# First-layer experts multiplied in float32 instead of in three parts, with the calls of a turn reordered

### Which function is being tuned?

```python
xn = _layernorm(x)
s = attention(xn, Wq, Wk, Wv, Wu, bu)      # 16 heads of 8 channels, softmax over 256 keys
for l in range(2):                          # two expert layers, 8 experts each, top 2 of 8
    logits = einsum('bsh,eh->bse', y, router_w[l]) + router_b[l]
    topk_idx = top_k(softmax(logits), 2)[1]
    out = zeros_like(y)
    for e in range(8):
        mask = (topk_idx == e).any(axis=-1)
        out = out + where(mask[..., None], einsum('bsh,dh->bsd', y, expert_w[l, e]) + expert_b[l, e], 0.0)
    y = out                                 # y is xn before layer 0
x = x + s * silu(y)
...                                         # the second block: a memory network and 16 routed experts of width 64
```

### What was edited?

For layer 0 each expert is one float32 product with the weights as loaded, in place of three fp32r products; the high and low weight tiles and their making are gone. GpSimd masks the float32 tokens `xnT2` (two experts in one instruction) instead of the high and low parts (one expert in each instruction), and both layers share one tile `xm`. The high and low parts of the tokens stay for the queries and keys. The calls in `turn` are reordered on TensorE, ScalarE, VectorE and GpSimd: TensorE's turn now starts where the turn before had reached `turn_output`, the score steps 0 and 1 stand between and behind the `weigh` calls, and `project_v` comes one sequence earlier and last. In the drain the calls that the new turn already contains are dropped.

```diff
@@ -171,11 +171,8 @@
         wk_hi, wk_lo = sb0("wk_hi", [P, NJ, P], F32R), sb0("wk_lo", [P, NJ, P], F32R)
         masks = sb0("masks", [P, 2, NMB, E0, S])
         mneg = sb0("mneg", [P, TT, NJ, P], F32R)
-        we_hi = sb0("we_hi", [P, E0, P], F32R)
-        we_lo = sb0("we_lo", [P, E0, P], F32R)
         xhl = sb0("xhl", [P, NXB, 2, S], F32R)
-        xm0 = sb0("xm0", [P, 2, 2, 2, S], F32R)
-        xm1 = sb0("xm1", [P, 2, 2, S])
+        xm = sb0("xm", [P, 2, 2, 2, S])
         xnT2 = sb0("xnT2", [P, NXB, S])
         yT = sb0("yT", [P, 2, S])
         mask0 = sb0("mask0", [P, 2, TT, 2 * E0])
@@ -194,7 +191,7 @@
         consts_in, weights_in, experts_in, vec_in = sem("consts_in"), sem("weights_in"), sem("experts_in"), sem("vec_in")
         late_in, x_in = sem("late_in"), [sem(f"x_in{q}") for q in range(4)]
         zeroed, forward_in = sem("zeroed"), sem("forward_in")
-        rep_split, exp_split = sem("rep_split"), sem("exp_split")
+        rep_split = sem("rep_split")
         dve_setup = sem("dve_setup")
         stats_ready, first_normed, rest_normed = sem("stats_ready"), sem("first_normed"), sem("rest_normed")
         early_normed, late_normed = sem("early_normed"), sem("late_normed")
@@ -588,24 +585,19 @@
                     if not here(n):
                         return
                     q = n % NMB
+                    src = yT[:, n % 2, :] if l else xnT2[:, n % NXB, :]
                     if c == 0:
                         pool.wait_ge(rows_in[l][q], 16 * (n // NMB + 1))
                         if l:
                             pool.wait_ge(yT_ready.sem, yT_ready.now(n))
                         else:
-                            pool.wait_ge(x_split.sem, x_split.now(n))
+                            pool.wait_ge(xnT_ready.sem, xnT_ready.now(n))
                     if c >= 2:
                         pool.wait_ge(chunk_used[l].sem, chunk_used[l].now(n, c - 1))
                     else:
                         pool.wait_ge(moe_made[l].sem, moe_made[l].now(n - 1))
-                    if l:
-                        pool.tensor_tensor(xm1[:, c % 2, :, :], masks[:, l, q, 2 * c:2 * c + 2, :],
-                                           yT[:, n % 2, :].unsqueeze(1).to_broadcast([P, 2, S]), ALU.mult).then_inc(chosen_x[l].sem, 1)
-                        return
-                    for e2 in range(2):
-                        ins = pool.tensor_tensor(xm0[:, c % 2, e2, :, :], xhl[:, n % NXB, :, :].bitcast(F32),
-                                                 masks[:, l, q, 2 * c + e2, :].unsqueeze(1).to_broadcast([P, 2, S]), ALU.mult)
-                    ins.then_inc(chosen_x[l].sem, 1)
+                    pool.tensor_tensor(xm[:, l, c % 2, :, :], masks[:, l, q, 2 * c:2 * c + 2, :],
+                                       src.unsqueeze(1).to_broadcast([P, 2, S]), ALU.mult).then_inc(chosen_x[l].sem, 1)
 
                 def split(f):
 
@@ -624,16 +616,16 @@
 
                 def turn(i):
                     n, o, e, a, b = i - 2, i - 1, i, i + 1, i + 2
-                    choose_tokens(o, 1, 2)
                     choose_tokens(o, 1, 3)
                     split(b)
                     choose_tokens(a, 0, 0)
+                    choose_tokens(a, 0, 1)
                     update(n)
-                    choose_tokens(a, 0, 1)
                     choose_tokens(a, 0, 2)
                     choose_tokens(a, 0, 3)
                     choose_tokens(e, 1, 0)
                     choose_tokens(e, 1, 1)
+                    choose_tokens(e, 1, 2)
 
 
                 def weigh_projections(f):
@@ -687,11 +679,7 @@
                 z = B - 1
                 for i in TURNS[:TURNS.index(B - 1)]:
                     turn(i)
-                    if i == TURNS[2]:
-                        pool.wait_ge(exp_split, 1)
-                        pool.tensor_tensor(we_lo[:, :, :], wT[:, T_EXP:T_EXP + E0, :], we_hi[:, :, :].bitcast(F32), ALU.subtract).then_inc(exp_split, 1)
-
-                choose_tokens(z - 1, 1, 2)
+
                 choose_tokens(z - 1, 1, 3)
                 update(z - 2)
                 choose_tokens(z, 1, 0)
@@ -866,19 +854,13 @@
                             pe.wait_ge(gT_ready.sem, gT_ready.now(n - 2))
                         pe.wait_ge(maskT_ready[l].sem, maskT_ready[l].now(n))
                         if n == 0 and l == 0:
-                            pe.wait_ge(exp_split, 2)
+                            pe.wait_ge(experts_in, 16)
                             pe.wait_ge(setup_made, 3)
                         nc.tensor.matmul(pb[:, 0:S], exp_bs[:, l, :], maskT0[:, l, n % 2, :], start=True, stop=False)
                     pe.wait_ge(chosen_x[l].sem, chosen_x[l].now(n, c + 1))
                     for e2 in range(2):
-                        end = c == NCH - 1 and e2 == 1
-                        if l == 0:
-                            nc.tensor.matmul(pb[:, 0:S], we_hi[:, 2 * c + e2, :], xm0[:, c % 2, e2, 0, :], start=False, stop=False)
-                            nc.tensor.matmul(pb[:, 0:S], we_hi[:, 2 * c + e2, :], xm0[:, c % 2, e2, 1, :], start=False, stop=False)
-                            last = nc.tensor.matmul(pb[:, 0:S], we_lo[:, 2 * c + e2, :], xm0[:, c % 2, e2, 0, :], start=False, stop=end)
-                        else:
-                            last = nc.tensor.matmul(pb[:, 0:S], wT[:, T_EXP + E0 + 2 * c + e2, :], xm1[:, c % 2, e2, :],
-                                                    start=False, stop=end)
+                        last = nc.tensor.matmul(pb[:, 0:S], wT[:, T_EXP + E0 * l + 2 * c + e2, :], xm[:, l, c % 2, e2, :],
+                                                start=False, stop=(c == NCH - 1 and e2 == 1))
                     last.then_inc((chunk_used if c < NCH - 1 else moe_made)[l].sem, 1)
 
                 def route_again(a):
@@ -923,38 +905,38 @@
 
                 def turn(i):
                     o, e, a, b, f = i - 1, i, i + 1, i + 2, i + 3
-                    mask_turn(e, 1)
-                    both_scores(e, o, 5, True, False)
-                    experts(o, 1, 2)
-                    project_k(a, 6)
-                    experts(o, 1, 3)
-                    turn_maxima(e, 0)
-                    weigh(o, 0)
-                    both_scores(e, o, 6, False, True)
-                    weigh(o, 1)
-                    both_scores(e, o, 7, False, False)
-                    project_v(b)
-                    weigh(o, 2)
-                    weigh(o, 3)
-                    both_scores(a, e, 0, False, False)
+                    turn_output(o)
+                    both_scores(a, e, 2, False, False)
                     experts(a, 0, 0)
                     mask_turn(b, 0)
-                    both_scores(a, e, 1, False, False)
                     experts(a, 0, 1)
                     turn_maxima(e, 1)
-                    both_scores(a, e, 2, False, False)
-                    turn_output(o)
                     both_scores(a, e, 3, False, False)
                     experts(a, 0, 2)
                     experts(a, 0, 3)
                     both_scores(a, e, 4, False, False)
-                    turn_tokens(f)
                     route_again(a)
                     turn_attention(o)
                     project_q(b, 5)
+                    turn_tokens(f)
                     experts(e, 1, 0)
                     experts(e, 1, 1)
                     unify(o)
+                    both_scores(a, e, 5, True, False)
+                    mask_turn(a, 1)
+                    experts(e, 1, 2)
+                    project_k(b, 6)
+                    experts(e, 1, 3)
+                    turn_maxima(a, 0)
+                    weigh(e, 0)
+                    both_scores(a, e, 6, False, True)
+                    weigh(e, 1)
+                    both_scores(a, e, 7, False, False)
+                    weigh(e, 2)
+                    both_scores(b, a, 0, False, False)
+                    weigh(e, 3)
+                    both_scores(b, a, 1, False, False)
+                    project_v(f)
 
 
 
@@ -1242,19 +1224,6 @@
                 for i in TURNS[:TURNS.index(B - 1)]:
                     turn(i)
 
-                mask_turn(z, 1)
-                both_scores(z, z - 1, 5, False, False)
-                experts(z - 1, 1, 2)
-                experts(z - 1, 1, 3)
-                turn_maxima(z, 0)
-                weigh(z - 1, 0)
-                both_scores(z, z - 1, 6, False, False)
-                weigh(z - 1, 1)
-                both_scores(z, z - 1, 7, False, False)
-                weigh(z - 1, 2)
-                weigh(z - 1, 3)
-                both_scores(B, z, 0, False, False)
-                both_scores(B, z, 1, False, False)
                 turn_output(z - 1)
                 both_scores(B, z, 2, False, False)
                 turn_maxima(z, 1)
@@ -1399,24 +1368,24 @@
 
                 def turn(i):
                     o, e, a, b, f, g = i - 1, i, i + 1, i + 2, i + 3, i + 4
+                    values_copy(b)
```

(51 more changed lines are left out.)

### What did one profiled run look like?

The page is one execution under the profiler, slowest core; times in us unless marked ns, Lnnn a source line. Parts: engine busy times, 40 slices in busy tenths (PEclk is TensorE's granted clock), DMA queues, the critical chain, the costliest instruction groups (busy, mean ns, idle before and its releaser), DMA issues.

```text
span 874.5 us, 17822 instructions
## 1 busy us (share of the span) xinstructions
PE 772.6 (88%) x6064; PEld 563.7 (64%) x6064; DVE 657.2 (75%) x1807; ACT 553.2 (63%) x915; POOL 362.9 (41%) x332
## 2 busy tenths in 40 slices
PE   0779999999999999999886999898999999999873
PEld 0666777777777777777654666566666666666652
DVE  7655667677677677776757778878888888888775
ACT  1234555555555555555468777788888888877751
POOL 4445766676667666676421222222212222222220
PEclk9658999999999999999989999999999999999976
DMA  7212212222122212221111000000000000000000
GB/s 244 98 73 74 98 57 92 98 98 90 60 97 99 79 69 98 99 97 50 50 55 46 0 11 23 7 16 22 22 22 22 22 22 22 23 10 19 22 7 18
DMA packets 19335, 48.79 MB, mean 56 GB/s; under 512 B 1712, under 2 KB 14512, under 8 KB 14896
## 3 DMA queue, kind: packets, MB, share of 16 engines
q1 hardware_dynamic: 18960, 47.39, 15.3%
q10 hardware_dynamic: 288, 0.28, 0.2%
HBM read 40.06 MB, written 2.36 MB: 49 GB/s over the span
## 4 chain that ended last, share of the span: by engine, by line
PE 47%; DVE 32%; issue 10%; ACT 5%; POOL 4%; DVEq 1%; DMA 0%; POOLq 0%; ACTq 0%
PE psum L835 7%; DVE mneg L1785 5%; PE psum L793 5%; PE psum L1049 4%; PE psum L880 4%; POOL xm L602 3%; DVE actT L2066 3%; PE psum L876 3%; PE psum L804 3%; PE psum L877 2%; PE psum L878 2%; DVE hh L1976 2%; PE psum L821 1%; PE psum L762 1%; PE psum L775 1%
## 5 line engine op out<-in xcount | busy, mean ns | idle before, releaser
L606 POOL TENSOR_TENSOR xm<-xhl,masks 128x512 fp32r<-128x512 f32 x128 | 160.3, 1280 | 89.3 <-PE psum L878 85.3
L1785 DVE TENSOR_REDUCE mneg<-psum 128x4 fp32r<-128x1024 f32 x128 | 156.7, 1224 | 48.1 <-PE psum L793 46.8
L1361 ACT ACTIVATE pT<-psum 128x1024 f32<-128x1024 f32 x128 | 130.8, 1022 | 96.0 <-PE psum L804 94.1
L602 POOL TENSOR_TENSOR xm<-masks,yT 128x512 f32<-128x512 f32 x64 | 80.5, 1278 | 67.8 <-PE psum L880 62.0
L670 POOL TENSOR_TENSOR slope<-slope,bell 128x512 f32<-128x512 f32 x32 | 39.9, 1267 | 107.8 <-DVE bell L1968 107.8
L793 PE MATMUL psum<-kst,qst 32*128 32x256 f32 x512 | 67.4, 338 | 15.0 <-DVE mneg L1785 10.2
L1049 PE MATMUL psum<-xnTs,wF 128*128 128x256 f32 x288 | 75.4, 392 | 0.5 <-ACT aTq L1592 0.2
L793 PEld LDWEIGHTS psum<-kst,qst 32*128 32x128 f32 x512 | 42.5, 194 | 50.1 <-issue 37.6
L1198 PE MATMUL psum<-actT,wF 128*128 128x256 f32 x288 | 74.2, 390 | 0.0
L804 PE MATMUL psum<-qst,kst 32*128 32x256 f32 x512 | 66.4, 333 | 2.8 <-ACT pT L1361 2.8
L835 PE MATMUL psum<-pT,v 128*32 128x256 f32 x1024 | 65.6, 384 | 0.2
(11 more groups left out here) (240 smaller groups left out, 1965.6 us busy)
## 6 DMA issues: line engine op xcount, KB each, us to landing
masks<-mask_rows SPq DMA_DIRECT2D x32, 1024.0 KB, 4.7
nwf<-vec SPq DMA_DIRECT2D x16, 192.0 KB, 2.2
x_all<-in_L_attn_x SPq DMA_DIRECT2D x4, 512.0 KB, 7.5
hz<-zeros SPq DMA_DIRECT2D x16, 128.0 KB, 2.0
out<-x_all SPq DMA_DIRECT2D x16, 128.0 KB, 1.8
wF<-weights SPq DMA_DIRECT2D x1, 1152.0 KB, 6.5
wT<-weights SPq DMA_DIRECT2D x1, 1088.0 KB, 8.6
cst<-consts SPq DMA_DIRECT2D x1, 834.5 KB, 6.6
```

Of the source, the lines that this page charges most:

```text
L602: pool.tensor_tensor(xm1[:, c % 2, :, :], masks[:, l, q, 2 * c:2 * c + 2, :], yT[:, n % 2, :].unsqueeze(1).to_broadcast([P, 2, S]), ALU.mu ...
L606: ins = pool.tensor_tensor(xm0[:, c % 2, e2, :, :], xhl[:, n % NXB, :, :].bitcast(F32), masks[:, l, q, 2 * c + e2, :].unsqueeze(1).to_broa ...
L1361: nc.scalar.activation(pT[:, (NU * e + u) % NPT, :, :, :].rearrange("p g c n -> p g (c n)"), scr[:, 1, :, :], ACT.Exp).then_inc(probs_read ...
L1785: dve.tensor_reduce(o, scr[:, 0, :, :].rearrange("p g (t n) -> p g t n", t=TT), AX_X, ALU.max, negate=True).then_inc(max_taken.sem, 1)
```

### What were the times without the change?

| | |
|---|---|
| time, median of 3 | 878.08 us (876.54 to 878.4) |
| profiled execution: its time, its span | 876.63 us, 874.5 us |
| busy, share of the span: TensorE | 772.6 us, 88% |
| VectorE | 657.2 us, 75% |
| ScalarE | 553.2 us, 63% |
| GpSimd | 362.9 us, 41% |
| masking of the layer-0 tokens on GpSimd | 128 instructions of 1280 ns, 160.3 us |
| first block, at its steady pace | one turn in 24.81 us (279.92 to 304.73 us) |

### Faster or slower?

The kernel needs nearly the same time, 0.34% more.

The changed kernel takes 879.03 us (median of 20, 877.02 to 880.66) against 876.75 us (median of 20) of the kernel before: ratio 1.0034, 95% interval 1.0025 to 1.0044. The medians differ by 2.3 us, the ratio stands for 3.0 us: it is slower by 2 to 3 us, where 871 us and a gain were forecast. The profiled execution took 880.64 us, its span is 878.7 us.

What follows compares the result with a forecast made beforehand. TensorE was taken to set the pace; 0.4 us less a turn, net of added work, gave -6 us over 16 turns, and setup perhaps 1 us less: 871 us, with 860 to 884 us in 8 of 10 cases.

Steps and rivals of the forecast that it cites:

- 1 us of setup: In the setup, no longer splitting the weights was to save perhaps 1 us.
- the lighter masking: On GpSimd, 5.1 us less masking a turn, paying only where TensorE waits before the keys' projection, about 0.3 us.
- the cost of float32: On TensorE, eight layer-0 experts go from 2.9 to 3.5 us: +0.6 us a turn, +10 us over 16 turns.
- 2.5 us of waits to be filled: On TensorE, about 22.3 us of real work in a 24.81 us turn, the other 2.5 us short waits.
- 0.4 us of net gain: In each turn, the new order was to save 0.4 us net of the added work: -6 us over 16 turns.
- the slots: Between score steps, longer fillers behind steps 2 and 3, one weighing behind 6, 7 and 0: 24.1 to 24.6 us a turn.
- The strongest way to the other side: On TensorE, waits only moved and longer products paid in full: 10 us more, 888 us; slower overall had chance 0.28.

### Why was the prediction wrong?

**What happened.** The change is slower because the float32 products cost TensorE time, and the new order gives almost none of it back, because nearly all of the time that it was to fill isn't there. With the format changed alone, a steady turn of 24.80 us became 25.22 us; with the new order as well 25.10 us. Thirteen turns of 0.31 us more are 4.1 us. The drain of the first block lost another 2.8 us to one moved VectorE call, and with this call moved back the kernel is 0.24% faster, level with the kernel before within its interval (ratio 1.0010, 0.9997 to 1.0023). The first turns, where GpSimd's lighter masking does pay, gave 3.1 us back. That start and drain nearly cancel is luck; the forecast had neither but for 1 us of setup.

**Right: the lighter masking brings little in the steady state.** GpSimd's 5.1 us less in each turn turned into idle time. The 0.3 us a turn that was hoped for before the keys' projection didn't come: with the format alone that projection still stands behind two maskings of layer 1 and the token split, which the change doesn't shorten (300.01 to 303.30 us), and the stretch from score step 5 to 6, where it lies, takes 5.75 us before and after. That the lighter masking is worth about 3 us in the first turns had not been foreseen. It is the masking, since in the new order with three products the third rounding of the keys, which ends the start-up here, began at 83.66 us with the parts masked in full and at 76.78 us with half of the masking (80.28 us before, 77.22 us after the change). Part of this may come through the clock: between 26 and 52 us TensorE's granted clock was 0.57 in the first of these kernels and 0.79 in the second, and 0.65 before and 0.79 after the change. How much, and whether the dropped split of the weights saved its 1 us, isn't shown; the kernel with half of the masking still makes that split and starts no later.

**Right in direction, mis-sized: the cost of float32.** The prediction had +0.6 us a turn, from pitches of 0.12 us for an fp32r product and 0.22 us for each half of a float32 one. With the new order and half of the masking, three fp32r products make a turn of 24.76 us and one float32 product 25.10 us: 0.34 us. The pitches were right, but with fp32r products three of the four chunks pay 0.20 to 0.22 us for their first product (two of four in the kernel before). The layer-0 products of a turn took 3.22 us in parts, not 2.9 us, and 3.66 us in float32, near the 3.5 us forecast: 0.44 us more, of which 0.34 us reach the turn. The Trainium skill, "TensorE: Matmul & The Clock Gate", in "Step-by-step: what each phase is for", says that weight loads are pulled ahead of running matmuls; the traces agree within a chunk (0.12 us with a weight load for each product). In a chunk that starts slowly the load for the second product begins 0.11 us behind the start of the first product, where within a chunk each next load begins 0.003 us behind the start of the running product; that this late load is the reason for the 0.22 us is likely, but wasn't tried.

**Wrong: 2.5 us of waits to be filled, and with it the 0.4 us of net gain.** This is the step that turned the sign. The prediction added the pitches of all matmuls, got 22.3 us of work for TensorE, and called the rest of the turn waits. With the maxima shortened, the changed kernel's turn is 24.28 us and its chain lies on TensorE throughout: so much it needs for itself, starts of chunks included. Less the 0.34 us of the format, the kernel before needed, by estimate, some 23.9 us of its 24.8 us; with its own maxima shortened it took 24.22 us, 0.27 us of it idle, which comes to the same. So 0.9 us of waits could be filled at most, and the added 0.34 us had to come out of them first. The busy time, which the prediction set aside, had been nearer: TensorE was busy 96.08 of 99.03 us, so idle for 0.74 us a turn. The pitches leave out what stands between groups: 0.1 to 0.2 us at the first matmul behind a wait, and score steps that took 0.87 us behind a weighing in place of about 0.5 us.

**Wrong: the slots.** The 24.1 to 24.6 us a turn came from adding up slots between score steps in the new order; the turn took 25.10 us. The prediction names no wait before the queries' projection, and that projection too waits for the maxima of step 4: 1.92 us, against 1.40 us with the maxima shortened. The two long stretches around the projections (4.20 and 5.75 us) didn't change at all. The order moved waits rather than filled them: four slots at the pitch of the maxima became three, two of which hold one weighing of 1.0 us and 0.55 us of scores, and wait for the rest. With the experts in float32 and GpSimd's load the same on either side, the old order took 25.22 us and the new one 25.10 us: the order is worth 0.12 us. (With three parts the new order took 24.76 us at half of the masking, the old one 24.80 us at the whole of it.)

**Not foreseen: the order needs the format.** With the new order and the parts masked in full the kernel took 932 us, 6.5% more. The products of chunks 0 and 1 come later in that order, and GpSimd, with two buffers, can't mask the next chunk before they are used; 2.56 us a chunk is then too slow, 1.28 us is not. With half of the masking, which leaves the low part of the tokens out, the same kernel took 872 us. So the two halves of the change can't be priced alone and added: +0.38% and +6.5% apart, +0.34% together.

**Not foreseen: the drain.** The prediction had no term for it, though the diff moves a call there across another: VectorE's attention step, which waits for TensorE, now stands before 4.6 us of statistics that wait for nothing, and the second block's first normalisation needs them. TensorE sat idle for 5.4 us behind this.

**The strongest way to the other side** was named, that the waits are only moved and the longer products paid in full, 10 us more, and in its mechanism it is nearly what happened. Its price was too high: the products cost 0.34 us and not 0.64 us a turn, some 5 us over 16 turns.

### What carries over to other kernels?

Before trusting that a new order fills idle time, find out how much there is: TensorE's idle time in the busy row (0.7 us a turn) was close to the 0.9 us that could be had. A sum of matmul pitches is a lower bound that was 1.6 us in 24 too low here, while shortening the suspected wait (half of each reduction) gave the real floor in one run. An order of calls is fitted to the producer's speed and the number of buffers, so price a change of format and a change of order together. Read the drain of a software pipeline as well as its turn: a call that waits, put ahead of calls that don't, cost as much there as the change lost in nine steady turns.

### What did the runs show of the hardware?

A float32 product of 128x128 weights on 256 columns has a pitch of 0.44 us (two instructions of 0.22 us), an fp32r one 0.12 us, at the full clock. Three fp32r products in place of one float32 product are thus 18% shorter by pitch (0.36 against 0.44 us), but over the four chunks of a turn only 12% (3.22 against 3.66 us).

GpSimd's multiplication of 128x512 float32 elements took 1.28 us, 2.5 ns for an element of a partition, whatever the output's format (fp32r or float32). The Trainium skill, "GPSIMD Engine Reference", section "3.1 Elementwise — side-by-side cycle accounting", gives 4497 ns for an addition of 2048 elements, 2.2 ns each; the instructions here are shorter (512 elements) and took somewhat more for each.

A VectorE maximum over 1024 elements of a partition in PSUM took 1.22 us and over 512 elements 0.69 us: 0.16 us fixed and 1.04 ns an element.
